# Attention per strip: eight image rows loaded singly, eight matmuls on the four column quarters, pooled rows stored once

## The chip, the cores and the metric

The kernel runs on one Trainium2 chip, on eight cores, one image each, in one launch. The cores exchange nothing. The metric is the device time of the slowest core, in microseconds (us).

## The reference, cut to what matters

Each image is 32 channels of 512 x 512 numbers in fp32. Two layers are computed; the change sits in the first.

```python
# layer 0, v = group_norm(x); each 2x2 block of v is scaled by a gate, then a 1x1 conv mixes channels
fs = conv1x1(concat([v * gate, v])) + conv_b
cm = jnp.max(fs, axis=1, keepdims=True)          # pooled over the 32 channels
ca = jnp.mean(fs, axis=1, keepdims=True)
att = conv7x7(concat([cm, ca]), convout_w)       # 2 planes in, 32 channels out, 'SAME'
x = x + sigmoid(att + convout_b) * fs
# layer 1: x = x + conv3x3(group_norm(x)) + bias
```

## The kernel before, in words

**Tiles.** An image is 64 tiles (`TILES`) of eight image rows. A tile stands in SBUF as `xt`: 128 partitions, which are four strips of two image rows (`SUB` = 4) times 32 channels, and 1024 numbers each (two rows of `W` = 512). A tile is 512 KB; 26 of the 64 fit (`XRING`), so 38 tiles (`STORED`) are written to `y_scratch` in DRAM during layer 0 and read back in layer 1.

**Four stages.** First all of x is read and its statistics are taken (L246, L638). Then a short stretch computes the scales of layer 0; in it ScalarE's queue also issues the DMAs that write zeros to `pooled_scratch` (L373). The third stage runs 73 steps over the tiles; the last is the 3x3 conv (L582), 32 phases of 32 x 32 matmuls on sixteen quadrants of the array.

**A step of the third stage.** In step n, TensorE mixes the channels of tile n (L482 and L500, 128 x 128 weights), transposes tile n-1 in eight blocks (L492) so that VectorE can take maximum and sum over channels (L715, L716), transposes these pooled rows (L510), and runs the attention conv of tile n-7 (L523). ScalarE copies the mixed tile to SBUF (L390), makes the gate (L400), copies the pooled rows of tile n-3 to `statT` and issues their store (L411, L234), and takes the sigmoid of tile n-8 (L422); VectorE multiplies (L733), GpSimd adds (L321). Each engine's order is written out by hand; semaphores join them.

**The attention conv.** The 7 x 7 conv over two planes is a matmul whose contraction runs over taps (image row, plane, dx). Its input `im` is read from `pooled_scratch` in DRAM, where each pooled row lies with a margin of zeros: seven reads, each shifted by one column, give the seven dx. Before, `pooled_scratch` holds every pooled row twice: copy 1 of image row h+1 stands right behind copy 0 of row h, so that one run of 1032 numbers (`TWO_ROWS`, 4128 bytes) covers an image row and the next. A tile needs `im` for two halves h, each of 4 image rows: nine window rows (`WIN7`) x 2 planes x 7 dx = 126 partitions (`TAPS`), loaded by a DMA of 112 partitions (`taps`, L258) and one of 14 (`last_taps`, L259). Matmul (r, h) has 64 output columns, two strips of 32 channels, and reads the run at offset 0 or `SROW`.

**Queues.** SP's queue issues, in the order of the steps, the four loads of `im` for a tile, a store of y and a load of x (each in four steps of five: `PACE`). `load_taps(n)` first waits for the store of pooled rows of tile n+1 (L253), then, as `im` has three slots (`IMRING`), for the attention matmuls of tile n-3 (L256). In the profile these waits are put down to L256 and to the issue at L258.

```python
pe.wait_ge(im_in[slot], 64 * (n // IMRING + 1))      # TensorE, ahead of L523
sp.wait_ge(att_done, n - IMRING + 1)                 # SP, ahead of L258
act.wait_ge(zeroed, 16 * -(-4 * SH // P))            # ScalarE, ahead of the first store L234
```

Of the kernel before, what the change touches and what calls it, by code (L numbers as in the profile page):

```python
# [15 lines left out]
ALU = mybir.AluOpType  # L16
# [4 lines left out]
P = 128  # L21
# [9 lines left out]


K7 = 7
WIN7 = K7 + 2
TAPS = WIN7 * 2 * K7
TAPS_8 = (WIN7 - 1) * 2 * K7
SROW = W + K7 + 1
TWO_ROWS = SROW + W
SH = H + K7 - 1


# [46 lines left out]
def build(nc, x, mlp_w, mlp_b, conv_wt, conv_b, att_wt, att_b, c3_wt, c3_b,  # L88
          ident_c, group_c, group_win_c, chscale_c, icentre_c, out):
    with ExitStack() as ctx:  # L90
        def sb(name, shape):
            return ctx.enter_context(nc.sbuf_tensor(name, shape, F32))
# [7 lines left out]

        pooled_d = nc.dram_tensor("pooled_scratch", (SH, 2, 2, SROW), F32, kind="Internal").ap()

        y_d = nc.dram_tensor("y_scratch", (STORED, P, N), F32, kind="Internal").ap()

# [9 lines left out]
        def att_banks(n):  # L116

            return ps_mix if n >= LAST_ATTS and (n - LAST_ATTS) % 2 == 0 else ps_att
# [5 lines left out]
        centre = sb("centre", [P, C])  # L124
        mix_w = sb("mix_w", [P, 2, P])
        mix_s = sb("mix_s", [P, 2, P])
        att_w = sb("att_w", [P, 64])
        att_s = sb("att_s", [P, 64])
        c3_w = sb("c3_w", [P, 3, 3, C])
        c3_s = sb("c3_s", [P, 3, 3, C])  # L130
        c3_f = sb("c3_f", [P, C])
# [20 lines left out]
        ot = mixed[:, 0:2 * OTRING, :].rearrange("p (s a) (b w) -> p s (a b) w", a=2, b=2)  # L152
        stat = sb("stat", [P, 2, STATS])
        statT = sb("statT", [STATS, 3, P])
        im = sb("im", [P, IMRING, 2, TWO_ROWS])
        bnx = sb("bnx", [P, TILES, 2, 6])
        gsum = sb("gsum", [P, TILES])
        ysq = sb("ysq", [P, TILES])
# [55 lines left out]
            tile = (GROUPS - 1 - f // 2) * GROUP + j  # L214
            return bass.AP(out.tensor, tile * P * N + f % 2 * C * N, [[N, C], [64 * N, 2], [1, N]])

        def pooled_rows(k, copy):

            row = k * ROWS + 3 - copy
            return bass.AP(pooled_d.tensor, (4 * row + copy) * SROW + 3, [[2 * SROW, 2 * ROWS], [1, W]])  # L220

        def taps(k, h):
            return bass.AP(pooled_d.tensor, (k * ROWS + 4 * h) * 4 * SROW,
                           [[2 * SROW, 2 * (WIN7 - 1)], [1, K7], [1, TWO_ROWS]])

        def last_taps(k, h):
            return bass.AP(pooled_d.tensor, (k * ROWS + 4 * h + WIN7 - 1) * 4 * SROW,
                           [[1, K7], [2 * SROW, 2], [1, TWO_ROWS]])  # L230

        def store_pooled(eng, n):
            for copy in range(2):
                eng.dma_start(pooled_rows(n, copy), statT[:, n % 3, :]).then_inc(pooled_out[n % 3], 16)  # L234

        block = ctx.enter_context(nc.Block())

# [1 line left out]
        @block.sync  # L239
        def _(sp):  # L240

            for i, n in enumerate(reversed(range(TILES))):

                if i >= XRING:
                    sp.wait_ge(bnx_done, i - XRING + 1)
                sp.dma_start(xt[:, n % XRING, :], x[n]).then_inc(x_in[n % XRING], 16)  # L246

            def load_taps(n):
                slot = n % IMRING


                for tile in ([0, 1] if n == 0 else [min(n + 1, TILES - 1)]):
                    sp.wait_ge(pooled_out[tile % 3], 32 * (tile // 3 + 1))  # L253

                if n >= IMRING:
                    sp.wait_ge(att_done, n - IMRING + 1)  # L256
                for h in range(2):
                    sp.dma_start(im[0:TAPS_8, slot, h, :], taps(n, h)).then_inc(im_in[slot], 16)  # L258
                    sp.dma_start(im[TAPS_8:TAPS, slot, h, :], last_taps(n, h)).then_inc(im_in[slot], 16)  # L259

            def store_y(n):
                slot = n % XRING

                sp.wait_ge(y_done, n + 1)
                sp.dma_start(y_d[n], xt[:, slot, :]).then_inc(y_out[slot], 16)

            def load_x(n):
                slot = n % XRING

                sp.wait_ge(y_out[slot], 16 * (n // XRING))  # L270
                sp.wait_ge(sq_done, n - XRING + 1)
                sp.dma_start(xt[:, slot, :], x[n]).then_inc(x_in[slot], 16)

            def load_y(k):
                slot = k % XRING

                sp.wait_ge(y_out[slot], 16 * (k // XRING + 1))

                held = k + XRING
                group = held // GROUP - (held % GROUP == 0)  # L280
                sp.wait_ge(c3_done, 2 * (GROUPS - group))
                sp.dma_start(xt[:, slot, :], y_d[k]).then_inc(y_in[slot], 16)

            for step in range(TILES + 2):

                taps_first = step >= TILES - 4
                if taps_first and step < TILES + 2:
                    load_taps(step - 2)
                for n in range(STORED):
                    if paced(LAG_STORE, n) == step:  # L290
                        store_y(n)
                    if paced(LAG_LOAD, n) == step:
                        load_x(n + XRING)
                if step >= 2 and not taps_first:
                    load_taps(step - 2)


            for k in reversed(range(STORED)):
                load_y(k)
# [28 lines left out]
        def _(act):  # L328
# [23 lines left out]
            for s in range(SUB):  # L352
                for part in range(2):
                    loads.append((mix_w[s * C:(s + 1) * C, part, s * C:(s + 1) * C],
                                  conv_wt[part * C:(part + 1) * C, :]))

            whole, below, row = K7 * 2 * K7, 2 * 2 * K7, 2 * K7
            loads.append((att_w[0:whole, 0:C], att_wt[:, :]))
            loads.append((att_w[below:TAPS_8, C:2 * C], att_wt[0:whole - row, :]))
            loads.append((att_w[TAPS_8:TAPS, C:2 * C],  # L360
                          att_wt[whole - row:whole, :].rearrange("(t d) c -> d t c", t=2)))
            for s in range(SUB):
                loads.append((c3_w[s * C:(s + 1) * C, :, :, :].rearrange("p a b o -> p (a b) o"),
                              c3_wt.rearrange("a b c o -> c (a b) o")))
# [2 lines left out]
                act.dma_start(dst, src).then_inc(weights_in, 16)  # L367

            act.wait_ge(bnx_done, TILES - 4)
            rows = pooled_d.rearrange("h t n w -> (h t n) w")  # L370
            for at in range(0, 4 * SH, P):
                m = min(P, 4 * SH - at)
                act.dma_start(rows[at:at + m, :], zeros[0:m, :]).then_inc(zeroed, 16)  # L373
            act.wait_ge(consts, 16 * SMALL_LOADS)

# [5 lines left out]
            for step in range(STEPS + 1):  # L381
                n = step - LAG_TR
                if 0 <= n < TILES:

                    act.wait_ge(mix_done, n + 1)

                    if n >= MRING:
                        act.wait_ge(y_done, n - MRING + 1)
                        act.wait_ge(sq_done, n - MRING + 1)
                    act.activation(mixed[:, n % MRING, :], ps_mix.rearrange("p a n -> p (a n)"),  # L390
                                   ACT.Identity, bias=px[:, 9:10]).then_inc(mixed_done, 1)
                n = step
                if n < TILES:

                    act.wait_ge(garg_done, n + 1)

                    if n >= 1:
                        act.wait_ge(prod_done, n)

                    act.activation(ps_gate.rearrange("p (j t) -> p j t", t=2),  # L400
                                   hmax[:, n % 2, :].rearrange("p (j t) -> p j t", t=1).broadcast_to([P, HW2, 2]),
                                   ACT.Sigmoid,
                                   bias=px[:, 7:8], scale=px[:, 6:7]).then_inc(gate_done, 1)
                n = step - LAG_STAT - 1
                if 0 <= n < TILES:

                    act.wait_ge(st_done, n + 1)

                    if n >= 3:
                        act.wait_ge(pooled_out[n % 3], 32 * (n // 3))  # L410
                    act.activation(statT[:, n % 3, :], ps_st, ACT.Copy).then_inc(statT_done, 1)  # L411

                    act.wait_ge(statT_done, n + 1)
                    if n == 0:
                        act.wait_ge(zeroed, 16 * -(-4 * SH // P))
                    store_pooled(act, n)
                n = step - LAG_SIG
                if 0 <= n < TILES:

                    act.wait_ge(att_done, n + 1)  # L420
                    att = att_banks(n).rearrange("p a n -> p (a n)")
                    act.activation(att, att, ACT.Sigmoid, bias=attb[:, :]).then_inc(sig_done, 1)  # L422
                n = step - LAG_ADD
                if 0 <= n < TILES:

                    act.wait_ge(y_done, n + 1)
                    act.activation(mixed[:, n % MRING, :], xt[:, n % XRING, :], ACT.Square, bias=px[:, 8:9],  # L427
                                   accum_out=ysq[:, n:n + 1]).then_inc(sq_done, 1)
# [25 lines left out]
        def _(pe):  # L454
# [17 lines left out]
            for step in range(STEPS):  # L472
# [39 lines left out]
                if 0 <= n < TILES:  # L512
# [6 lines left out]
                    elif n >= 1:  # L519
                        pe.wait_ge(gated, n)  # L520
                    for r in range(2):
                        for h in range(2):
                            last = pe.matmul(att_banks(n)[64 * h:64 * h + 64, r, :], att_s[0:TAPS, :],  # L523
                                             im[0:TAPS, slot, h, r * SROW:r * SROW + W], start=True, stop=True)
                    last.then_inc(att_done, 1)


# [61 lines left out]
        def _(dve):  # L589
# [44 lines left out]
            for i, n in enumerate(reversed(range(TILES))):  # L634
# [5 lines left out]
                if i == TILES // 2:  # L640
                    dve.wait_ge(consts, 16 * SMALL_LOADS)
                    dve.wait_ge(weights_in, 16 * WEIGHT_LOADS)

                    dve.tensor_scalar(att_s[:, :], att_w[:, :], chscale[:, 0:1], None, ALU.mult)\
                        .then_inc(weights_set, 1)
                    dve.tensor_scalar(twob[:, :], mlpb[:, :], 2.0, None, ALU.mult).then_inc(weights_set, 1)

# [136 lines left out]


SMALL_LOADS = 12
WEIGHT_LOADS = 2 * SUB + 3 + SUB


# [48 lines left out]
```

## Time and profile before

| | before |
|---|---|
| median of 2 runs | 986.66 us (984.66 to 988.66) |
| the profiled execution | 988.68 us |
| its span on the slowest core (core 1) | 986.1 us |
| spans of the eight cores | 968.3 to 986.1 us |
| TensorE busy over the span | 776.8 us (79%) |
| VectorE, ScalarE, GpSimd busy | 551.2, 311.8, 229.9 us |
| moved by DMA | 203.94 MB, 207 GB/s over the span |
| attention matmuls of the first tile and of the last start | 176.1 and 607.9 us |

The span runs from a core's first instruction to its last; the execution's own time is 2.6 us more than the span of its slowest core. A matmul of fp32 numbers is two records in the profile, so "x8" at L523 is the four matmuls of a tile. The DMA share is the busy share of a core's 16 DMA engines; q1 is the queue that SP issues on, q10 that of ScalarE.

### The profile page before, as it was taken

To read this page: it belongs to the slowest core of one execution; us is meant where nothing else is said; L and a number is where in the kernel's file an instruction comes from. 1 tells how busy PE (TensorE), PEld (TensorE's weight loads), DVE (VectorE), ACT (ScalarE), POOL (GpSimd) and SP (SyncE) were. 2 spreads that over 40 slices of the span, in tenths; PEclk is the share of its full clock that TensorE was granted. 3 is DMA by queue.
4 is the path that set the end of the run, shared out by engine and by line. 5 is a ranking of instruction groups with operands and counts; after the bars stand their busy time and mean duration, and the time that the engine had idled before them with its cause. 6 is when DMAs were issued, how large, how long until landed. Compare 5 with 4: busy or idle time off the path is not lost.

```text
span 986.1 us, 25118 instructions; the slowest of 8 cores (968.3 to 986.1 us)
## 1 busy us (share of the span) xinstructions
PE 776.8 (79%) x10852; PEld 375.7 (38%) x10852; DVE 551.2 (56%) x815; ACT 311.8 (32%) x423; POOL 229.9 (23%) x132
## 2 busy tenths in 40 slices
PE   0000067999979878889998986989898999999996
PEld 0000034444434333334433431544444545456563
DVE  5678868999978887978998973111111101111111
ACT  0000033566646554655665665000000101001010
POOL 0000022355535443544554455000000000000000
PEclk9999999999989999989999999989999999999999
DMA  8999703789999999999999875155555656654545
GB/s 258 317 337 336 288 17 96 205 245 274 251 268 260 256 261 258 246 264 272 261 278 266 211 196 137 46 152 173 173 173 173 175 172 195 182 164 94 126 97 122
DMA packets 70771, 203.94 MB, mean 207 GB/s; under 512 B 13039, under 2 KB 21487, under 8 KB 70663
## 3 DMA queue, kind: packets, MB, share of 16 engines
q1 hardware_dynamic: 44704, 159.92, 56.6%
q10 hardware_dynamic: 25959, 42.43, 16.1%
q8 instruction: 85, 1.39, 0.6%
q14 instruction: 23, 0.19, 0.1%
HBM read 140.33 MB, written 61.98 MB: 205 GB/s over the span
## 4 chain that ended last, share of the span: by engine, by line
PE 55%; DMA 27%; issue 5%; SPq 4%; ACT 3%; DVE 2%; ACTq 2%; POOLq 0%; POOL 0%; DVEq 0%
PE ps L582 34%; DMA im<-pooled_scratch 13%; DMA xt<-x_dram 8%; PE ps L482 6%; PE ps L500 6%; PE ps L523 6%; DMA pooled_scratch<-statT 6%; PE ps L492 3%; SPq L246 2%; ACTq L373 1%; ACTq L234 1%; SPq L258 1%; SPq L259 1%; ACT ps L422 1%; ACT mixed L390 1%
## 5 line engine op out<-in xcount | busy, mean ns | idle before, releaser
L582 PE MATMUL ps<-xt,c_s 32*32 32x511 f32 x8180 | 322.9, 606 | 22.0 <-issue 20.0
L582 PEld LDWEIGHTS ps<-xt,c_s 32*32 32x32 f32 x8180 | 164.1, 103 | 156.4 <-issue 79.3
L777 DVE TENSOR_SCALAR mixed<-ps,py 128x1024 f32<-128x1024 f32 x32 | 41.1, 1284 | 309.1 <-PE ps L582 309.1
L321 POOL TENSOR_TENSOR xt<-xt,mixed 128x1024 f32<-128x1024 f32 x64 | 150.5, 2352 | 221.1 <-DVE hmax L704 203.2
L523 PE MATMUL ps<-im,att_s 126*64 126x512 f32 x512 | 129.7, 629 | 41.1 <-DMA im<-pooled_scratch 39.0
L482 PE MATMUL ps<-xt,mix_s 128*128 128x512 f32 x256 | 131.4, 637 | 8.5 <-ACT mixed L390 8.5
L440 ACT ACTIVATE mixed<-ps,py 128x1024 f32<-128x1024 f32 x32 | 35.7, 1115 | 323.9 <-PE ps L582 323.9
L500 PE MATMUL ps<-prod,mix_s 128*128 128x512 f32 x256 | 123.0, 603 | 1.0 <-DVE prod L724 0.9
L309 POOL TENSOR_TENSOR vsum<-xt 128x512 f32<-128x512 f32 x64 | 81.5, 1274 | 163.4 <-DMA xt<-x_dram 114.7
L733 DVE SCALAR_TENSOR_TENSOR mixed<-mixed,ps 128x1024 f32<-128x1024 f32 x64 | 78.1, 1221 | 57.1 <-ACT ps L422 56.9
L390 ACT ACTIVATE mixed<-ps,px 128x1024 f32<-128x1024 f32 x64 | 71.4, 1115 | 105.3 <-PE ps L500 105.1
L422 ACT ACTIVATE ps<-ps,attb 128x1024 f32<-128x1024 f32 x64 | 69.6, 1088 | 101.3 <-issue 57.1
L638 DVE BATCH_NORM_STATS2 bnx<-xt 128x6 f32<-128x512 f32 x128 | 81.3, 683 | 32.0 <-DMA xt<-x_dram 31.5
L466 PE MATMUL ps<-px,group 128*128 128x1 f32 x2 | 0.6, 348 | 120.3 <-DVEq L603 120.3
L724 DVE SCALAR_TENSOR_TENSOR prod<-xt,px,ps 128x1024 f32<-128x1024 f32 x64 | 81.5, 1273 | 10.7 <-ACT ps L400 10.7
L482 PEld LDWEIGHTS ps<-xt,mix_s 128*128 128x128 f32 x256 | 45.2, 197 | 93.8 <-issue 93.8
L715 DVE TENSOR_REDUCE stat<-ps 128x32 f32<-128x1024 f32 x64 | 77.9, 1217 | 0.0
L716 DVE TENSOR_REDUCE stat<-ps 128x32 f32<-128x1024 f32 x64 | 77.7, 1213 | 0.0
L523 PEld LDWEIGHTS ps<-im,att_s 126*64 126x64 f32 x512 | 31.9, 139 | 115.8 <-issue 59.1
L427 ACT ACTIVATE mixed<-xt,px 128x1024 f32<-128x1024 f32 x64 | 72.9, 1140 | 5.0 <-POOL xt L321 5.0
L492 PEld LDWEIGHTS ps<-ident,mixed 128*128 128x128 f32 x512 | 59.5, 141 | 35.3 <-issue 34.3
L492 PE MATMUL ps<-ident,mixed 128*128 128x128 f32 x512 | 66.5, 273 | 0.1
(84 smaller groups left out, 407.7 us busy)
## 6 DMA issues: line engine op xcount, KB each, us to landing
im<-pooled_scratch SPq DMA_DIRECT2D x128, 451.5 KB
xt<-x_dram SPq DMA_DIRECT2D x102, 512.0 KB, 18.0
out_dram<-mixed ACTq DMA_DIRECT2D x128, 256.0 KB, 4.5
y_scratch<-xt SPq DMA_DIRECT2D x38, 512.0 KB, 16.8
xt<-y_scratch SPq DMA_DIRECT2D x38, 512.0 KB, 7.2
im<-pooled_scratch SPq DMA_DIRECT2D x128, 56.4 KB
pooled_scratch<-zeros ACTq DMA_DIRECT2D x16, 260.0 KB
pooled_scratch<-statT ACTq DMA_DIRECT2D x128, 32.0 KB, 7.4
```

The source lines that it names most:

```text
L309: pool.tensor_tensor(vsum[:, n % 2, :], xt[:, slot, 0:W], xt[:, slot, W:N], ALU.add)\
L321: pool.tensor_tensor(xt[:, slot, :], xt[:, slot, :], mixed[:, n % MRING, :], ALU.add)\
L390: act.activation(mixed[:, n % MRING, :], ps_mix.rearrange("p a n -> p (a n)"), ACT.Identity, bias=px[:, 9:10]).then_inc(mixed_done, 1)
L422: act.activation(att, att, ACT.Sigmoid, bias=attb[:, :]).then_inc(sig_done, 1)
L482: pe.matmul(ps_mix[:, r, :], mix_s[:, 1, :], xt[:, slot, r * W:(r + 1) * W], start=True, stop=False)
L492: last = pe.transpose(ps_tr[:, b // CH, b % CH * P:b % CH * P + P], mixed[:, n % MRING, b * P:(b + 1) * P], ident[:, :])
L500: last = pe.matmul(ps_mix[:, r, :], mix_s[:, 0, :], prod[:, n % 2, r * W:(r + 1) * W], start=False, stop=True)
L523: last = pe.matmul(att_banks(n)[64 * h:64 * h + 64, r, :], att_s[0:TAPS, :], im[0:TAPS, slot, h, r * SROW:r * SROW + W], start=True, stop= ...
L582: last = pe.matmul(to, w, rows, start=(at == 0), stop=(at == 8))
L638: last = dve.bn_stats(bnx[:, n, r, :], xt[:, slot, r * W:(r + 1) * W])
L724: dve.scalar_tensor_tensor(out=prod[:, new % 2, :].rearrange("p (r w) -> p r w", r=2), in0=xt[:, new % XRING, :].rearrange("p (r w) -> p r ...
L733: dve.scalar_tensor_tensor(out=mixed[:, n % MRING, :], in0=mixed[:, n % MRING, :], scalar=1.0, in1=att_banks(n).rearrange("p a n -> p (a n ...
```

## The change

`im` is now loaded per strip: for each of the four strips eight window rows (`IM_ROWS`) x 2 planes x 7 dx = 112 partitions of 512 numbers (2048 bytes), one DMA each. Eight matmuls of 32 output columns take the place of four of 64, each on the quarter of the array's columns that belongs to its strip; the two image rows of a strip use the same `im` with two weight sets (`att_w[:, r, :]`, shifted by one window row) instead of two offsets into it. Pooled rows are stored once, `pooled_scratch` has half the size, and half as many zeros are written.

```diff
-TAPS = WIN7 * 2 * K7
-TAPS_8 = (WIN7 - 1) * 2 * K7
+TAPS_ROW = 2 * K7
+IM_ROWS = K7 + 1
+TAPS = TAPS_8 = IM_ROWS * TAPS_ROW
-        im = sb("im", [P, IMRING, 2, TWO_ROWS])
+        im = sb("im", [P, IMRING, SUB, W])
-        def taps(k, h):
-            return bass.AP(pooled_d.tensor, (k * ROWS + 4 * h) * 4 * SROW,
-                           [[2 * SROW, 2 * (WIN7 - 1)], [1, K7], [1, TWO_ROWS]])
-
-        def last_taps(k, h):
-            return bass.AP(pooled_d.tensor, (k * ROWS + 4 * h + WIN7 - 1) * 4 * SROW,
-                           [[1, K7], [2 * SROW, 2], [1, TWO_ROWS]])
+        def pooled_rows(k):
+
+            return bass.AP(pooled_d.tensor, (k * ROWS + 3) * 2 * SROW + 3, [[SROW, 2 * ROWS], [1, W]])
+
+        def taps(k, s):
+
+            return bass.AP(pooled_d.tensor, (k * ROWS + 2 * s) * 2 * SROW, [[SROW, 2 * IM_ROWS], [1, K7], [1, W]])
         def store_pooled(eng, n):
-            for copy in range(2):
-                eng.dma_start(pooled_rows(n, copy), statT[:, n % 3, :]).then_inc(pooled_out[n % 3], 16)
+            eng.dma_start(pooled_rows(n), statT[:, n % 3, :]).then_inc(pooled_out[n % 3], 16)
...
-                for h in range(2):
-                    sp.dma_start(im[0:TAPS_8, slot, h, :], taps(n, h)).then_inc(im_in[slot], 16)
-                    sp.dma_start(im[TAPS_8:TAPS, slot, h, :], last_taps(n, h)).then_inc(im_in[slot], 16)
+                for s in range(SUB):
+                    sp.dma_start(im[0:TAPS, slot, s, :], taps(n, s)).then_inc(im_in[slot], 16)
...
-            for at in range(0, 4 * SH, P):
-                m = min(P, 4 * SH - at)
+            for at in range(0, 2 * SH, P):
+                m = min(P, 2 * SH - at)
                 act.dma_start(rows[at:at + m, :], zeros[0:m, :]).then_inc(zeroed, 16)
...
                     for r in range(2):
-                        for h in range(2):
-                            last = pe.matmul(att_banks(n)[64 * h:64 * h + 64, r, :], att_s[0:TAPS, :],
-                                             im[0:TAPS, slot, h, r * SROW:r * SROW + W], start=True, stop=True)
+                        for s in range(SUB):
+                            last = pe.matmul(att_banks(n)[s * C:(s + 1) * C, r, :], att_s[0:TAPS, r, :],
+                                             im[0:TAPS, slot, s, :], start=True, stop=True)
```

On SP's queue, in the middle of the third stage, this stands in a row before (112x1x1032 is the DMA `taps`, 14x1x1032 the DMA `last_taps`):

```order
L272 DMA xt<-x_dram 128x1024
L258 DMA im<-pooled_scratch 112x1x1032
L259 DMA im<-pooled_scratch 14x1x1032
L258 DMA im<-pooled_scratch 112x1x1032
L259 DMA im<-pooled_scratch 14x1x1032
L272 DMA xt<-x_dram 128x1024
L265 DMA y_scratch<-xt 128x1024
```

And now, at the same place:

```order
L262 DMA xt<-x_dram 128x1024
L255 DMA y_scratch<-xt 128x1024
L249 DMA im<-pooled_scratch 112x1x512 x4
L262 DMA xt<-x_dram 128x1024
L249 DMA im<-pooled_scratch 112x1x512 x4
```

There are still four loads for a tile, now of one shape; the order among tiles, x and y is as it was. On ScalarE's queue, from the zeros to the first store of pooled rows, this stands before:

```order
L373 DMA pooled_scratch<-zeros 128x520 x16
L373 DMA pooled_scratch<-zeros 24x520
L332 ACT_TABLE_LOAD
L332 ACTIVATE px<-px 128x1
...
L411 ACTIVATE statT<-ps 64x128
L234 DMA pooled_scratch<-statT 16x4x128 x2
```

And now:

```order
L360 DMA pooled_scratch<-zeros 128x520 x8
L360 DMA pooled_scratch<-zeros 12x520
L322 ACT_TABLE_LOAD
L322 ACTIVATE px<-px 128x1
...
L398 ACTIVATE statT<-ps 64x128
L225 DMA pooled_scratch<-statT 16x4x128
```

Eight DMAs fewer stand ahead of the root in L332, and one store per tile instead of two. On TensorE the row `L523 MATMUL ps<-im,att_s 64x512 x4` of each step becomes `L510 MATMUL ps<-im,att_s 32x512 x8`; nothing else moves there.

## Rows read from the trace of the kernel before

**Rows 1.** The page: its head, and its second part in 40 slices.

```profile
span 986.1 us, 25118 instructions; the slowest of 8 cores (968.3 to 986.1 us)
...
DMA  8999703789999999999999875155555656654545
```

**Rows 2.** Busy time of the engines by stretch, core 1.

```profile
176.00:235.00 59.00, 58.89 (x226) 25.61 (x225) 55.75 (x79) 37.03 (x52) 29.15 (x17) 1.00 0.85 240
235.00:560.00 325.00, 296.13 (x1106) 127.96 (x1106) 282.51 (x399) 187.27 (x265) 157.76 (x88) 0.97 0.98 259
622.00:980.00 358.00, 332.96 (x9218) 183.56 (x9217) 47.04 (x67) 35.67 (x32) 0.00 (x0) 0.98 0.53 150
```

**Rows 3.** The chain that ended last: start, duration, what; two attention convs in a row.

```profile
182.63 1.87 PE ps L523 x8
...
189.12 1.87 PE ps L523 x8
```

**Rows 4.** Who waited for whom from 240 to 560 us: total, times, longest.

```profile
PEld ps L523 <- DMA im<-pooled_scratch: 40.9, 21, 5.0
PE ps L523 <- DMA im<-pooled_scratch: 28.5, 16, 4.4
```

**Rows 5.** The same stretch, waits of SP's queue.

```profile
SPq L256 <- PE ps L523: 81.1, 33, 5.1
SPq L258 <- DMA pooled_scratch<-statT: 69.6, 35, 6.1
```

**Rows 6.** The chain from 300 to 400 us: one turn through a slot of im.

```profile
354.05 1.96 PE ps L523 x8
...
358.35 21.10 DMA im<-pooled_scratch
...
379.49 2.64 PE ps L523 x8
```

**Rows 7.** DMA from 240 to 540 us: packets, queues, issues by line.

```profile
DMA packets 27748, 78.27 MB, mean 261 GB/s; under 512 B 4177, under 2 KB 9414, under 8 KB 27728
q1 hardware_dynamic: 21182, 75.35, 93.7%
q10 hardware_dynamic: 6546, 2.69, 4.2%
im<-pooled_scratch SPq DMA_DIRECT2D x82, 451.5 KB
xt<-x_dram SPq DMA_DIRECT2D x33, 512.0 KB, 16.5
y_scratch<-xt SPq DMA_DIRECT2D x31, 512.0 KB, 17.3
```

**Rows 8.** DMA from 20 to 90 us, while x is read: SP's queue.

```profile
q1 hardware_dynamic: 6243, 22.73, 94.6%
```

**Rows 9.** DMA from 566 to 596 us, im with hardly any x or y: SP's queue.

```profile
q1 hardware_dynamic: 1635, 5.71, 73.2%
```

**Rows 10.** DMA from 700 to 900 us, the 3x3 conv: SP's queue.

```profile
q1 hardware_dynamic: 3970, 14.43, 22.2%
```

**Rows 11.** Instructions that touch pooled_scratch: durations in ns, min/median/max.

```profile
L234 ACTq DMA_DIRECT2D pooled_scratch<-statT x128: 524/567/1644, 148.9 to 588.8; - x128
L258 SPq DMA_DIRECT2D im<-pooled_scratch x128: 572/587/1396, 157.4 to 600.4; - x128
L259 SPq DMA_DIRECT2D im<-pooled_scratch x128: 755/767/1712, 158.1 to 601.0; - x128
```

**Rows 12.** Timeline around the scales of layer 0.

```profile
111.39 11.96 ACTq L373 DMA_DIRECT2D pooled_scratch<-zeros  x17
122.09 0.16 DVE L616 TENSOR_SCALAR px<-ps 128x1 f32<-128x1 f32 x1 [0.68 <-PE ps L468]
123.44 1.28 ACT L332 ACT_TABLE_LOAD   x1 [123.44 <-issue]
```

**Rows 13.** Timeline of TensorE in the 3x3 conv: sixteen records in 0.84 us.

```profile
889.41 0.84 PE L582 MATMUL ps<-xt,c_f 32*32 32x512 f32 x16
```

More of the change, by code:

```diff
@@ L33 @@
 K7 = 7
-WIN7 = K7 + 2
-TAPS = WIN7 * 2 * K7
-TAPS_8 = (WIN7 - 1) * 2 * K7
+TAPS_ROW = 2 * K7
+IM_ROWS = K7 + 1
+TAPS = TAPS_8 = IM_ROWS * TAPS_ROW
 SROW = W + K7 + 1
-TWO_ROWS = SROW + W
 SH = H + K7 - 1
@@ L98, in sems @@
             return [sem(f"{name}{i}") for i in range(n)]
-        pooled_d = nc.dram_tensor("pooled_scratch", (SH, 2, 2, SROW), F32, kind="Internal").ap()
+        pooled_d = nc.dram_tensor("pooled_scratch", (SH, 2, SROW), F32, kind="Internal").ap()
         y_d = nc.dram_tensor("y_scratch", (STORED, P, N), F32, kind="Internal").ap()
@@ L126, in build @@
         mix_s = sb("mix_s", [P, 2, P])
-        att_w = sb("att_w", [P, 64])
-        att_s = sb("att_s", [P, 64])
+        att_w = sb("att_w", [P, 2, C])
+        att_s = sb("att_s", [P, 2, C])
         c3_w = sb("c3_w", [P, 3, 3, C])
@@ L215, in out_rows @@
             return bass.AP(out.tensor, tile * P * N + f % 2 * C * N, [[N, C], [64 * N, 2], [1, N]])
-        def pooled_rows(k, copy):
-            row = k * ROWS + 3 - copy
-            return bass.AP(pooled_d.tensor, (4 * row + copy) * SROW + 3, [[2 * SROW, 2 * ROWS], [1, W]])
-        def taps(k, h):
-            return bass.AP(pooled_d.tensor, (k * ROWS + 4 * h) * 4 * SROW,
-                           [[2 * SROW, 2 * (WIN7 - 1)], [1, K7], [1, TWO_ROWS]])
-        def last_taps(k, h):
-            return bass.AP(pooled_d.tensor, (k * ROWS + 4 * h + WIN7 - 1) * 4 * SROW,
-                           [[1, K7], [2 * SROW, 2], [1, TWO_ROWS]])
+        def pooled_rows(k):
+            return bass.AP(pooled_d.tensor, (k * ROWS + 3) * 2 * SROW + 3, [[SROW, 2 * ROWS], [1, W]])
+        def taps(k, s):
+            return bass.AP(pooled_d.tensor, (k * ROWS + 2 * s) * 2 * SROW, [[SROW, 2 * IM_ROWS], [1, K7], [1, W]])
         def store_pooled(eng, n):
-            for copy in range(2):
-                eng.dma_start(pooled_rows(n, copy), statT[:, n % 3, :]).then_inc(pooled_out[n % 3], 16)
+            eng.dma_start(pooled_rows(n), statT[:, n % 3, :]).then_inc(pooled_out[n % 3], 16)
         block = ctx.enter_context(nc.Block())
@@ L252, in load_taps @@
                 for tile in ([0, 1] if n == 0 else [min(n + 1, TILES - 1)]):
-                    sp.wait_ge(pooled_out[tile % 3], 32 * (tile // 3 + 1))
+                    sp.wait_ge(pooled_out[tile % 3], 16 * (tile // 3 + 1))
                 if n >= IMRING:
                     sp.wait_ge(att_done, n - IMRING + 1)
-                for h in range(2):
-                    sp.dma_start(im[0:TAPS_8, slot, h, :], taps(n, h)).then_inc(im_in[slot], 16)
-                    sp.dma_start(im[TAPS_8:TAPS, slot, h, :], last_taps(n, h)).then_inc(im_in[slot], 16)
+                for s in range(SUB):
+                    sp.dma_start(im[0:TAPS, slot, s, :], taps(n, s)).then_inc(im_in[slot], 16)
             def store_y(n):
@@ L355, in _ @@
                                   conv_wt[part * C:(part + 1) * C, :]))
[L357 to L361, printed above, removed]
+            for r in range(2):
+                loads.append((att_w[r * TAPS_ROW:r * TAPS_ROW + K7 * TAPS_ROW, r, :], att_wt[:, :]))
             for s in range(SUB):
@@ L369, in _ @@
             act.wait_ge(bnx_done, TILES - 4)
-            rows = pooled_d.rearrange("h t n w -> (h t n) w")
-            for at in range(0, 4 * SH, P):
-                m = min(P, 4 * SH - at)
+            rows = pooled_d.rearrange("h t w -> (h t) w")
+            for at in range(0, 2 * SH, P):
+                m = min(P, 2 * SH - at)
                 act.dma_start(rows[at:at + m, :], zeros[0:m, :]).then_inc(zeroed, 16)
@@ L409, in _ @@
                     if n >= 3:
-                        act.wait_ge(pooled_out[n % 3], 32 * (n // 3))
+                        act.wait_ge(pooled_out[n % 3], 16 * (n // 3))
                     act.activation(statT[:, n % 3, :], ps_st, ACT.Copy).then_inc(statT_done, 1)
@@ L414, in _ @@
                     if n == 0:
-                        act.wait_ge(zeroed, 16 * -(-4 * SH // P))
+                        act.wait_ge(zeroed, 16 * -(-2 * SH // P))
                     store_pooled(act, n)
@@ L642, in _ @@
                     dve.wait_ge(weights_in, 16 * WEIGHT_LOADS)
-                    dve.tensor_scalar(att_s[:, :], att_w[:, :], chscale[:, 0:1], None, ALU.mult)\
+                    dve.tensor_scalar(att_s[:, :, :], att_w[:, :, :], chscale[:, 0:1], None, ALU.mult)\
                         .then_inc(weights_set, 1)
@@ L786 @@
 SMALL_LOADS = 12
-WEIGHT_LOADS = 2 * SUB + 3 + SUB
+WEIGHT_LOADS = 2 * SUB + 2 + SUB
 def kernel(x, L0_conv_mlp_w, L0_conv_mlp_b, L0_conv_conv_w, L0_conv_conv_b, L0_conv_convout_w,
```

## The prediction

> **What bounds the kernel now.** I read the page first. Its second part shows the DMA engines busy at nine tenths through most of the first stage and again through slices 9 to 22 [rows 1]; the change touches only the attention conv's input, so the stage to look at is the third, which ends near 620 us. The busy times by stretch split it in two. From 176 to 235 us TensorE is busy for 58.89 of 59 us and the DMA share is 0.85; from 235 to 560 us TensorE is busy for 296 of 325 us and the DMA share is 0.98 [rows 2]. The 3x3 conv after 622 us has a DMA share of 0.53 and keeps its work. So TensorE sets the pace early and the transfers set it afterwards.
>
> The pace of each is to be had. In the first part two attention convs start at 182.63 and 189.12 us, 6.49 us apart, with no gap on TensorE [rows 3]: that is TensorE's own price of a tile. From 240 to 540 us there are 82 issues of the large load of im, two per tile, so 41 tiles in 300 us: 7.32 us a tile [rows 7]. The 0.83 us between the two is TensorE waiting, mostly ahead of L523 for im, 28.5 us in 16 waits and 40.9 us on the weight side, which overlap [rows 4]. SP's queue is no source of it by itself: it sits waiting for L523 (81.1 us) and for the pooled rows (69.6 us) [rows 5], and a load of im takes 21.1 us from issue to landing, with a full queue ahead of it [rows 6].
>
> **The change part by part.** First the transfers, in engine-us (one of 16 engines busy for one us). From 240 to 540 us SP's queue takes 93.7% of 300 x 16, 4498 engine-us, for 75.35 MB [rows 7]: 59.7 per MB, 246 ns for a run of 4128 bytes. The x and y part of it can be priced apart. In the 3x3 conv runs of 4096 bytes cost 22.2% of 200 x 16 for 14.43 MB, 202 ns each [rows 10]. At that price the 64 x and y DMAs (33 + 31, 128 runs each) take 1655 engine-us, and im is left with 2843: 69.3 per tile, 275 ns for each of its 252 runs. The stretch in which im moves nearly alone gives 73.2% of 30 x 16 for 5.71 MB, 254 ns a run [rows 9], so im is dearer than x even alone.
>
> After the change a tile takes 448 runs of 2048 bytes, 0.92 MB where it was 1.04 MB. No row shows a run of 2048 bytes. The nearest rows are on both sides: a store of pooled rows, 64 runs of 512 bytes and 16 completions, costs 4.2% of 4800 over 2.69 MB, that is 82 stores, 2.46 engine-us each, 38 ns a run at most [rows 7]; and im's 246 to 275 ns at 4128 bytes. The straight line between them gives 126 to 139 ns at 2048, so 56.6 to 62.1 engine-us for a tile, a saving of 5.4 to 7.2 against 62.0 and 69.3. One store of pooled rows goes as well: 2.46. Together 7.9 to 9.7 engine-us, 0.49 to 0.60 us of all sixteen. I take 0.55. A tile then asks 7.32 - 0.55 = 6.77 us of the transfers, still above TensorE's 6.49, so the transfers stay the bound and the whole 0.55 counts: over 325 / 7.32 = 44.4 tiles it is 24.4 us. The 9 tiles before 235 us gain nothing. Bounds of this term: if a tile falls to TensorE's 6.49, 37 us are gained; the other end is the rival on small runs, below.
>
> The Trainium skill, "DMA: Bandwidth & Descriptors", section "Why small descriptors are slow", has a fixed price of some three beats of 32 bytes per packet, which speaks against shorter runs. By it 448 x (2048 + 96) stands to 252 x (4128 + 96) as 0.90 where the bytes alone give 0.88; as an estimate that takes 0.08 us from the gain of a tile, 3.6 us in all.
>
> TensorE: L523 becomes 16 records of 32 columns where there were 8 of 64, in 1.87 us [rows 3]. Four quarters side by side need as many rounds as two halves did. That quarters do run side by side is in the 3x3 conv, where 16 records, each some 0.59 us long, lie within 0.84 us [rows 13]. So I take nothing for it. The upper bound is the 3x3 conv's own mean: 332.96 us for 9218 records of a sixteenth of the array [rows 2], 36.1 ns, times 4 for a quarter and times 16 is 2.31 us, 0.44 more than now. The weight loads run beside the matmuls as before.
>
> Issues: a tile's loads cost SP's queue 2 x (0.587 + 0.767) = 2.71 us and will cost 2.35 us if all are like L258, 3.07 if like L259 [rows 11]; with 7 us a tile and SP mostly waiting, neither counts. ScalarE's queue loses one issue of 0.57 us a tile, which brings the pooled rows, the sigmoid and what follows a little forward; hidden behind TensorE's other work, worth nothing until the last tile. There the missing issue, 12% fewer bytes and a shorter row of issues stand on the path: 1.5 us.
>
> Head of the third stage: 17 issues of zeros hold ScalarE's queue for 11.96 us until 123.4, while VectorE's last step ahead of the root ends at 122.25 [rows 12]. Nine issues at 0.70 us end near 117.7, and the root then waits for VectorE: a gain of 1.2 us, not of 5.6.
>
> Sum: 24.4 + 1.2 + 1.5 = 27 us. With the two needs only 0.28 us apart, stalls of either side (up to 5 us each [rows 4]) no longer disappear in the other's slack; I give back 3 us, and get 24. The profiled execution took 988.68 us, so 964.7; it stands 2.0 us above the median of the runs, so the forecast for the median is 963 us. The other cores start from lower spans and shrink by as much, so core 1 stays the slowest.
>
> **The rivals.** (a) Short runs carry a price of their own. im's run costs 275 ns where x's costs, at best, 94.6% of 70 x 16 for 22.73 MB, 191 ns [rows 8]. If the 84 ns between them belong to each run and not to its bytes (overlapping, unaligned reads from one small region), a run of 2048 costs 96 + 84 = 180 ns: 80.6 engine-us a tile against 69.3, less 2.46, +8.9, 0.55 us a tile and 24 us in all: 1010 us, slower. It decides from 160 ns a run (448 x 160 = 69.3 + 2.46); 2% slower needs 176. For it: im is dear even when it moves alone [rows 9]. Against it: the 512-byte runs at 38 ns, though these are writes.
>
> (b) The transfers are not the bound, the turn through im's three slots is: L523, issue, 21.1 us of landing, L523 again, 25.4 us for three tiles [rows 6]. If the landing time stays, the tile stays at 7.3 us and only head and tail are won: 984 us. Against it: a share of 0.98 [rows 2] says that the landing time is a queue, and queues shrink with bytes.
>
> (c) The load of 14 partitions uses few engines. The 27748 packets have 4177 under 512 bytes, which are completions; 16 for each of 82 large loads, 64 x and y DMAs and 82 stores make 3648, and 529 over 82 small loads is 6.5, so about seven engines with two runs each [rows 7]. If it is always the same seven, each carries 18 runs of im and 12.5 of x and y a tile where the other nine carry 14 and 12.5; afterwards all carry the like of 14. The fullest engine's work falls by 13%, the tile to 6.4 us, below TensorE's 6.49. TensorE sets the pace: 37 + 3 us gained, 947 us. Against it: nine idle engines would lower the mean share by some 7%, and it is 0.98. The Trainium skill, "DMA: Bandwidth & Descriptors", section "Why a DMA increments its semaphore by 16 and not by 1", says that a copy uses as many engines as divide both sides' slowest dimensions, and the lowest-numbered ones; by that rule it is always the same seven.
>
> (d) The quarters overlap no better than the mean of the 3x3 conv: TensorE's tile is 6.93, 0.39 us gained on 44.4 tiles and 0.44 lost on 9: -17 + 4 - 3, 971 us. If only two of four overlapped, L523 would double, 8.36 us a tile, +63 us, 1050 us; rows 13 speak against it.
>
> **How the numbers follow.** Two executions of the kernel differ by 4 us, so 2%, about 20 us, is what a measurement of it can tell from no change; the limits are 967 and 1006. Forecast (955 to 970): 0.36. (c) 947: 0.13. (d) 971 and what lies between it and the forecast: 0.10. (b) 984, with a small loss or gain about it: 0.20. (a) from 992 to 1015: 0.19, of which two thirds beyond 1006; (d) with halves only: 0.02. Faster by over 2%: 0.36 less a little, plus 0.13, 0.46. Slower by over 2%: 0.16. Within: 0.38. The range from 945 to 1008 leaves out the far end of (a) and little else.
>
> **What would show it.** im's loads as runs of 2048 bytes at 126 to 139 ns, the tile from 240 to 540 us at 6.8 us, the DMA share still above 0.9, waits of L523 for im down by more than half, L523's records still 1.87 us a tile, the root at 122.3 us. A tile above 7.3 us with fewer bytes moved would prove (a); landing times near 21 us with a share near 0.85 would prove (b); TensorE busy throughout proves (c). The prediction fails most easily at the price of a 2048-byte run, which no row shows.

## Result and profile after

The changed kernel takes 952.4 us (median of 11 runs, 947.18 to 1028.24) beside 986.51 us for the kernel before (10 runs, 979.78 to 1045.24): ratio 0.9667, 95% interval 0.9629 to 0.9704. Its profiled execution took 951.85 us, on core 1, again the slowest. The 952.4 us lie inside the range forecast (945 to 1008 us), but below the stretch given for the forecast itself (955 to 970 us). (Runs in which one die was slowed, the highest times of each kernel among them, are left out of every ratio here, and e9, with one run left, has none.)

The page of the changed kernel, its head and the busy share of the DMA engines in 40 slices, answers to [rows 1]:

```profile
span 949.6 us, 26069 instructions; the slowest of 8 cores (934.9 to 949.6 us)
...
DMA  8999711589999899999999761456556566535444
```

Busy time by stretch, core 1, as [rows 2] (the third stage now ends 32 us earlier):

```profile
176.00:235.00 59.00, 59.00 (x300) 25.52 (x299) 56.96 (x81) 36.80 (x52) 30.05 (x17) 1.00 0.82 199
235.00:540.00 305.00, 297.13 (x1496) 126.76 (x1498) 288.06 (x409) 190.45 (x271) 162.22 (x91) 0.98 0.96 263
```

TensorE was busy for 91% of the long stretch and is now busy for 97%. The chain that ended last, which ran on core 1 mostly through loads of im and stores of pooled rows, now runs through TensorE for about three quarters of the stage. Two attention convs in a row, as in [rows 3], late in it:

```profile
409.99 1.85 PE ps L510 x16
411.84 1.91 PE ps L469 x4
413.76 0.87 PE ps L479 x8
414.63 1.72 PE ps L487 x4
416.35 0.11 PE ps L497
416.46 1.85 PE ps L510 x16
```

That is 6.47 us a tile, and L510 costs 1.85 us with its sixteen records where L523 cost 1.87 with eight. Waits from 240 to 540 us, as in [rows 4] and [rows 5] (total, times, longest):

```profile
PEld ps L510 <- DMA im<-pooled_scratch: 10.7, 5, 4.5
PE ps L510 <- DMA im<-pooled_scratch: 7.9, 4, 3.9
...
SPq L249 <- DMA pooled_scratch<-statT: 56.9, 29, 3.8
SPq L247 <- PE ps L510: 33.6, 24, 3.2
```

TensorE's wait for im fell from 28.5 to 7.9 us. Core 1 waits the longest; the other cores wait 0.9 to 4.4 us in the same stretch. DMA from 240 to 500 us, where core 1 still had x and y traffic, as in [rows 7]:

```profile
DMA packets 31583, 68.72 MB, mean 264 GB/s; under 512 B 4055, under 2 KB 6487, under 8 KB 31560
q1 hardware_dynamic: 28520, 67.19, 94.1%
q10 hardware_dynamic: 3040, 1.25, 2.1%
im<-pooled_scratch SPq DMA_DIRECT2D x155, 224.0 KB, 7.8
xt<-x_dram SPq DMA_DIRECT2D x31, 512.0 KB, 11.5
y_scratch<-xt SPq DMA_DIRECT2D x30, 512.0 KB, 11.7
```

155 loads are 38.75 tiles, 6.71 us a tile where the same count gave 7.32 before. SP's queue takes 94.1% of 260 x 16 engine-us, 101.0 per tile (109.7 before), and ScalarE's 2.3 (4.9 before). The 61 x and y DMAs at the same 202 ns a run as in the prediction leave 135 ns for a run of 2048 bytes; the single DMA records of the trace give 135 to 138 ns on each core.

Around the scales, as in [rows 12]:

```profile
115.63 5.90 ACTq L360 DMA_DIRECT2D pooled_scratch<-zeros  x9
126.33 0.16 DVE L603 TENSOR_SCALAR px<-ps 128x1 f32<-128x1 f32 x1 [0.68 <-PE ps L455]
126.63 1.28 ACT L322 ACT_TABLE_LOAD   x1 [126.63 <-DVEq L604]
```

ScalarE is free at 121.5 us, and its table load for the root now waits for VectorE's step.

### The profile page after: what moved, and what is told of

It is laid out like the page before. It is cut to its first block, busy times and chain, and to the rows that moved or that the text cites. A ratio compares the mean times of both kernels' runs of the same rounds, so it can differ in the third digit from the quotient of the medians.

```text
span 949.6 us, 26069 instructions; the slowest of 8 cores (934.9 to 949.6 us)
## 1 busy us (share of the span) xinstructions
PE 762.4 (80%) x11364; PEld 370.3 (39%) x11364; DVE 549.5 (58%) x815; ACT 310.4 (33%) x423; POOL 230.7 (24%) x132
## 4 chain that ended last, share of the span: by engine, by line
PE 72%; DMA 14%; issue 4%; SPq 4%; DVE 3%; ACT 2%; POOL 1%; POOLq 0%; DVEq 0%; ACTq 0%
PE ps L569 35%; PE ps L469 11%; PE ps L510 10%; PE ps L487 10%; DMA xt<-x_dram 10%; PE ps L479 5%; DMA im<-pooled_scratch 4%; SPq L249 2%; SPq L237 2%; DVE bnx L625 1%; DMA pooled_scratch<-statT 1%; ACT mixed L377 1%; POOL xt L311 1%; PE ps L497 1%; DVE px L589 0%
## 5 line engine op out<-in xcount | busy, mean ns | idle before, releaser
L569 PE MATMUL ps<-xt,c_s 32*32 32x511 f32 x8180 | 317.1, 600 | 23.7 <-issue 21.7
L510 PE MATMUL ps<-im,att_s 112*32 112x512 f32 x1024 | 128.0, 619 | 15.0 <-DMA im<-pooled_scratch 13.5
L469 PE MATMUL ps<-xt,mix_s 128*128 128x512 f32 x256 | 129.3, 628 | 8.5 <-ACT mixed L377 8.5
L487 PE MATMUL ps<-prod,mix_s 128*128 128x512 f32 x256 | 120.6, 593 | 0.9 <-DVE prod L711 0.9
L479 PE MATMUL ps<-ident,mixed 128*128 128x128 f32 x512 | 66.4, 273 | 0.0
L510 PEld LDWEIGHTS ps<-im,att_s 112*32 112x32 f32 x1024 | 27.3, 111 | 90.6 <-issue 68.8
```

Source lines behind the costliest of these rows:

```text
L469: pe.matmul(ps_mix[:, r, :], mix_s[:, 1, :], xt[:, slot, r * W:(r + 1) * W], start=True, stop=False)
L479: last = pe.transpose(ps_tr[:, b // CH, b % CH * P:b % CH * P + P], mixed[:, n % MRING, b * P:(b + 1) * P], ident[:, :])
L487: last = pe.matmul(ps_mix[:, r, :], mix_s[:, 0, :], prod[:, n % 2, r * W:(r + 1) * W], start=False, stop=True)
L510: last = pe.matmul(att_banks(n)[s * C:(s + 1) * C, r, :], att_s[0:TAPS, r, :], im[0:TAPS, slot, s, :], start=True, stop=True)
L569: last = pe.matmul(to, w, rows, start=(at == 0), stop=(at == 8))
```

## Experiments

The stage and the tile are taken from one trace of each kernel in the same way: the third stage is the time from the start of the first attention matmul to that of the last, the tile the mean pace from the mix of tile 16 to that of tile 54, both the median of the eight cores. The time is the median of all runs; the ratio is to the kernel before on the same chip (984.1 us for e1 to e4, 991.1 us for e5 to e8, 974.3 us for e9 to e12).

The stage leaves out the 3x3 conv, whose clock varies, but it doesn't correct for the chip: the one trace of the kernel before was not taken beside the experiments. The span of the median core shows how far apart that puts them: in the kernel before it is 976.6 us in that trace, and on average 969.5, 967.0 and 961.4 us in its runs beside e1 to e4, e5 to e8 and e9 to e12. So a stage 5 to 10 us shorter than 425.6 shows nothing by itself, and the ratio decides. The pace of 6.47 us a tile is not touched by this: the changed kernel, e7 and e8 all show it.

| kernel | third stage us | tile us | time us | ratio (95%) |
|---|---|---|---|---|
| before | 425.6 | 7.21 | 986.5 | 1 |
| changed | 392.6 | 6.58 | 952.4 | 0.967 (0.963 to 0.970) |
| e1 short runs, in before | 424.9 | 7.23 | 996.9 | 1.015 (1.004 to 1.026) |
| e2 last load on 16 engines, in before | 424.7 | 7.14 | 987.1 | 1.003 (0.998 to 1.008) |
| e3 copy not stored, in before | 407.9 | 6.81 | 965.9 | 0.982 (0.973 to 0.992) |
| e4 no last load, in before | 401.2 | 6.69 | 965.7 | 0.979 (0.971 to 0.987) |
| e5 second store, in changed | 423.0 | 7.22 | 988.7 | 1.006 (0.999 to 1.012) |
| e6 four slots, in before | 416.8 | 6.97 | 989.2 | 1.003 (0.995 to 1.011) |
| e7 four slots, in changed | 389.5 | 6.47 | 956.4 | 0.972 (0.958 to 0.986) |
| e8 pace 4:3, in changed | 389.5 | 6.47 | 953.9 | 0.974 (0.961 to 0.988) |
| e9 second store late, in changed | 407.5 | 6.89 | 975.5 | none |
| e10 copy late, in before | 418.9 | 7.11 | 978.9 | 1.004 (1.000 to 1.007) |
| e11 ScalarE delay, in changed | 404.5 | 6.73 | 967.3 | 0.989 (0.979 to 0.999) |
| e12 not stored, delay, in before | 403.8 | 6.72 | 961.3 | 0.987 (0.983 to 0.990) |

**e1.** The large load of each half as two loads of 2048-byte runs:

```diff
-                    sp.dma_start(im[0:TAPS_8, slot, h, :], taps(n, h)).then_inc(im_in[slot], 16)
+                    for r in range(2):
+                        sp.dma_start(im[0:TAPS_8, slot, h, r * SROW:r * SROW + W], taps(n, h, r))\
+                            .then_inc(im_in[slot], 16)
```

> The kernel before, with the 112-partition load of each half issued as two loads of 2048-byte runs at the two offsets that the matmuls read: the same bytes within 1%, 448 + 28 runs of im per tile where there were 252. If a run has no price of its own beyond some 10 ns (its bytes decide; 137 ns a run, as in the changed kernel's trace): 984 to 994 us. If each run carries the 84 ns of the rival on short runs (180 ns): 448 x 180 + 28 x 268 ns = 88 engine-us against 68, 1.3 us a tile, about 1040 us.

The third stage is the same within 1 us with 476 runs where there were 252, as far as the traces can be compared: a run has no price of its own near the 84 ns of the rival, which asked for about 1040 us. The single records give 131 to 136 ns a run. The kernel as a whole took 1.5% longer (0.4 to 2.6%), just beyond the 994 us expected. In its trace the time lies behind the last attention matmul (379 us on the median core, 372 before), where the instructions are the same; in the 3x3 conv the profiled execution had a granted clock of 0.90, with 1.00 in the third stage (core 0, the columns of [rows 2]):

```profile
240.00:540.00 300.00, 285.15 (x1075) 122.63 (x1074) 275.32 (x386) 183.46 (x258) 154.12 (x86) 1.00 0.99 273
630.00:960.00 330.00, 314.48 (x8231) 174.92 (x8203) 42.29 (x58) 32.37 (x29) 0.00 (x0) 0.90 0.53 153
```

Why it was 0.90 is open; no run ties it to the edit.

**e2.** The load of 14 partitions as one of 16, from 16 different rows. Only its place and size matter; the ninth window row gets wrong numbers.

```diff
-            return bass.AP(pooled_d.tensor, (k * ROWS + 4 * h + WIN7 - 1) * 4 * SROW,
-                           [[1, K7], [2 * SROW, 2], [1, TWO_ROWS]])
+            return bass.AP(pooled_d.tensor, (k * ROWS + 4 * h + 1) * 4 * SROW,
+                           [[2 * SROW, 16], [1, TWO_ROWS]])
```

> The kernel before, with the 14-partition load replaced by one of 16 partitions from 16 different rows (16 runs on 16 engines instead of 14 runs on about seven; it fetches the wrong taps for the ninth window row, so the output is not the reference's). Bytes rise by 0.8%. If the load's few engines are what holds the tile up (balance): a fall towards TensorE's pace, 950 to 965 us. If the bytes decide: 986 to 990 us.

The load does reach more engines: the 4-byte completions rise from 104 to 121 a tile. The time does not change. Balance among the engines was not what held the tile up.

**e3.** Pooled rows stored once in the kernel before (`for copy in range(1)`, and 16 for 32 in the waits).

> The kernel before, with the second copy of the pooled rows not stored (its half of the scratch keeps zeros, so odd image rows of the attention conv are computed on zeros). If a store costs what its packets take, 2.46 engine-us: 0.15 us a tile, 6 to 8 us less, 978 to 981 us. If its short writes also slow the reads of the same region, or its issue on ScalarE's queue counts: 965 to 975 us.

The tile is 0.40 us shorter, not 0.15. The DMA records between the mixes of tiles 16 and 54 say where: the store's own runs fall from 4.4 to 2.1 engine-us a tile, but im's 252 runs fall too, from 260 to 251 ns (65.6 to 63.3 engine-us), and those of x and y by 0.5. Together 5.1 engine-us, 0.32 us on sixteen engines. The edit also lets the pooled rows land sooner: SP's wait for them, from 240 to 540 us on core 1, falls from 66.4 to 28.4 us. How much of the gain is that wait no run takes apart; e10, below, speaks against much of it.

**e4.** The `last_taps` loads left out, and the matmuls on 112 partitions.

> The kernel before, with the 14-partition loads and the ninth window row left out (the 7x7 conv lacks that row's taps). If the bytes decide: 28 runs of 268 ns less, 0.47 us a tile, about 20 us, 965 to 969 us. If balance decides, and the transfers fall below TensorE's pace: 948 to 955 us, the same as for the 16-partition load.

The tile is 0.52 us shorter and the stage 24 us, of which the ratio confirms 20: the price of 28 runs (0.47 us a tile) and a little from x and y, whose runs cost 202 ns where they cost 210. Read with e2, it was the bytes that counted, not the engines they sat on. The changed kernel moves e4's bytes of im within 1% and e3's one store. The two stages together would give 42 us, the two ratios 38; TensorE's pace in every tile, as in e8, gives 36; the changed kernel's stage is 33 us shorter.

**e5.** In the changed kernel a second store of the same rows, to a tensor that nothing reads:

```diff
-            eng.dma_start(pooled_rows(n), statT[:, n % 3, :]).then_inc(pooled_out[n % 3], 16)
+            for d in (pooled_d, second_d):
+                eng.dma_start(pooled_rows(n, d), statT[:, n % 3, :]).then_inc(pooled_out[n % 3], 16)
```

> The changed kernel, with a second store of the pooled rows per tile put back, into a DRAM tensor that nothing reads. If a store costs only its own packets (2.3 engine-us, 0.15 us a tile), the transfers stay near TensorE's pace: 953 to 957 us. If it also makes the runs beside it dearer, as leaving it out of the kernel before suggested (0.35 us a tile): 6.8 us a tile, 962 to 970 us.

Both expectations were too small: the whole gain is gone, for 32 KB a tile. The chain of this kernel from 300 us on (core 4: start, duration, what) shows something that the changed kernel's chains don't show, a loop between ScalarE and VectorE in which TensorE takes no part:

```profile
324.48 0.70 issue
325.46 0.53 ACTq L228
326.02 2.09 ACTq L228
328.15 1.10 ACT ps L412
329.52 0.90 issue
330.50 0.60 DVE vmax L675
331.90 0.44 DVE hmax L694
332.38 0.70 issue
333.37 0.53 ACTq L228
333.92 2.11 ACTq L228
336.08 1.10 ACT ps L412
```

The loop is: gate (L390), pooled rows to SBUF, first issue 0.53 us, second issue 2.1 us, sigmoid (L412), VectorE's product with it and the maxima of the next tile, gate again. It takes 7.9 us here. From the sigmoid's start to the next gate's every core takes 4.22 to 4.25 us on average and 4.19 at the least, so the loop has next to no slack on any of them; in the changed kernel that stretch takes 4.9 to 5.0 us. The loop is e5's bound in most tiles, at 6.84 to 7.41 us a tile by core. The second issue alone, in ns (min/median/max, cores 4 and 1); from 250 to 520 us it averages 1.0 to 1.6 us by core:

```profile
L228 ACTq DMA_DIRECT2D second_scratch<-statT x64: 526/728/2582, 152.5 to 583.1; - x64
...
L228 ACTq DMA_DIRECT2D second_scratch<-statT x64: 526/1010/3301, 148.6 to 587.3; - x64
```

**e9** moves that issue behind the sigmoid, out of the loop, with a semaphore of its own.

```diff
                     act.activation(att, att, ACT.Sigmoid, bias=attb[:, :]).then_inc(sig_done, 1)
+                n = step - LAG_STAT - 1
+                if 0 <= n < TILES:
+                    act.dma_start(pooled_rows(n, second_d), statT[:, n % 3, :]).then_inc(second_out[n % 3], 16)
```

> The changed kernel with the unread second store back, but issued on ScalarE's queue behind the sigmoid of the step instead of ahead of it, and with a semaphore of its own, so that SP's loads don't wait for it. The bytes and runs are those of e5. If the second store costs by its transfers: 985 to 990 us, as e5. If it costs by its issue (1.0 to 1.6 us of ScalarE's queue between the gate and the sigmoid, in a loop ScalarE, VectorE, ScalarE once a step): 952 to 960 us.

About half comes back: the stage takes 407.5 us, between 392.6 and 423.0. (Cores 0 and 1 had a granted clock of 0.96 and 0.95; cores 2 to 7, at 0.98 to 0.99, give 402 to 412 us.) What is won is the issue's place and SP's wait for the second landing, which the edit took away together. What is left, 0.31 us a tile, goes with dearer transfers, as im's runs cost 142 ns where they cost 135 in the changed kernel. The traces of e5, e9 and the changed kernel were not taken side by side, so the halves are rough.

**e11** adds to the changed kernel only time on ScalarE, a copy in the place of the second issue:

```diff
                     store_pooled(act, n)
+                    act.activation(spare[:, :].rearrange("p (r w) -> p r w", r=2),
+                                   zeros[:, 0:W].rearrange("p (r w) -> p r w", r=1).broadcast_to([P, 2, W]), ACT.Copy)
```

> The changed kernel with a copy of 128 x 1024 numbers of SBUF on ScalarE (about 1.1 us) in the place of the second issue; no transfer is added. If the loop of ScalarE and VectorE is what e5 lengthened: a tile takes 6.8 to 7.1 us, 970 to 985 us. If e5's loss was transfers or SP's wait for the second landing: 952 to 956 us.

The time is a little below the forecast for the loop and far above the other; by the ratio, 0.989 where the changed kernel has 0.967, two thirds of the gain are gone with no transfer added. The copy's cost, and two attention convs in a row:

```profile
L405 ACT ACTIVATE spare<-zeros 128x1024 f32<-128x1024 f32 x39 | 41.2, 1057 | 23.5 <-ACT statT L399 23.5
```

```profile
312.42 1.85 PE ps L513 x16
...
319.15 1.85 PE ps L513 x16
```

On ScalarE of the same core, the gate, the sigmoid and the next gate:

```profile
306.86 0.78 ACT L388 ACTIVATE ps<-hmax,px 128x512 f32<-128x512 f32 x1
...
309.40 1.07 ACT L412 ACTIVATE ps<-ps,attb 128x1024 f32<-128x1024 f32 x1
...
313.58 0.78 ACT L388 ACTIVATE ps<-hmax,px 128x512 f32<-128x512 f32 x1
```

A tile takes 6.73 us on all eight cores: 2.54 from gate to sigmoid, and 4.19 from there to the next gate, the least that e5 has too. In the changed kernel gate to sigmoid takes 1.56 us. So the loop itself takes 1.56 + 4.19 = 5.75 us, and TensorE's 6.47 hides up to 0.72 us more in it.

**e10 and e12** ask the same of the kernel before: the copy's store behind the sigmoid, and e3 with a copy of 128 x 512 on ScalarE in its place.

> The kernel before with the store of copy 1 issued behind the sigmoid; all transfers as before. If in that kernel too the issue's place costs (the loop ScalarE, VectorE, ScalarE takes some 7.0 us a step with both issues in it): 968 to 978 us. If the transfers' work is its bound: 984 to 990 us, or a little more, since the copy lands later.

> The kernel before with copy 1 not stored, as e3 (966 us there), and a copy of 128 x 512 numbers on ScalarE (0.6 to 0.8 us) in the place of its issue. If e3's 17 us came from the issue's time in the loop: 980 to 986 us. If they came from the transfers (packets, slower reads beside them, the later landing): 965 to 970 us. Odd image rows of the attention conv are computed on zeros, as in e3.

In the kernel before the second issue averages 0.73 to 0.91 us in the same stretch, and sigmoid to gate takes 4.53 to 4.75 us: the loop has 0.3 to 0.6 us of slack behind the transfers. e10's ratio is 1.004 (1.000 to 1.007), so taking the issue out of the loop won nothing; its stage is 7 us shorter than 425.6, but spans on this chip are shorter too (961.4 us against 976.6), so that shows nothing. SP's wait for the pooled rows fell there too, from 66.4 to 42.0 us on core 1, and bought no time either. e12's copy takes 0.63 us, and its ratio, 0.987, agrees with e3's 0.982 within their intervals. So e3's gain came in the main from the transfers; up to a few us of it may be the issue's. In the changed kernel, with the second issue kept, the loop would have been the bound (e5).

**e6, e7.** `XRING = 25`, `IMRING = 4`, in the kernel before and in the changed one.

> The kernel before with four slots of im instead of three, paid for with one slot of x (25 instead of 26, so one tile more is stored and read back, about 1 us of traffic in each of two stages). If the turn through the three slots holds the tile up: the loads start a tile earlier, and the tile falls towards 6.5 us, 950 to 965 us. If the transfers' work is the bound: 984 to 990 us.

> The changed kernel with four slots of im and 25 of x. The few waits for im that are left on the slowest core (15 us of TensorE's idle time ahead of the attention conv) come where the queue is fullest. If a deeper buffer rides them out: 943 to 950 us. If they are a lack of transfer rate: 951 to 955 us.

In the kernel before the ratio is 1.003 (0.995 to 1.011): a fourth slot wins nothing that shows, and the transfers' work is the bound. The stage is 9 us shorter than 425.6, but so are spans on this chip (967.0 against 976.6). In the changed kernel all cores but one come to 6.47 to 6.52 us a tile.

**e8.** `PACE = 4, 3` in the changed kernel.

> The changed kernel with y stored and x loaded in three steps of four instead of four of five. The transfers' work per tile in the third stage falls by 0.05 x 1 MB, about 0.17 us, below TensorE's 6.47 us, and the stage with x and y traffic becomes three steps longer. If the slower cores' waits are a lack of rate: 945 to 950 us. If a late x load now holds the last tiles: above 955 us.

All eight cores run at TensorE's 6.47 us a tile. On core 5:

```profile
240.00:540.00 300.00, 299.27 (x1525) 129.16 (x1524) 293.65 (x415) 195.33 (x278) 166.28 (x93) 1.00 0.90 265
```

e7 and e8 take 3 us from the stage, which is less than their runs on the chip can tell; neither is shown to be faster than the changed kernel. Beyond them TensorE and VectorE (293.65 of 300 us) would have to do less.

## Why the prediction was right, and where it was off

- **The bound and its pace.** Right. Transfers at 7.3 us a tile stood over TensorE's 6.49: e3 and e4 (fewer bytes, shorter tile) and e2 and e6 (balance and a fourth slot change nothing) bear it out.
- **A run of 2048 bytes at 126 to 139 ns.** Right: 135 to 138 measured. im's engine time fell from 65.6 to 60.1 engine-us a tile by the records between the mixes of tiles 16 and 54, 5.5, the lower end of the 5.4 to 7.2 forecast.
- **The store, 2.46 engine-us or 0.15 us a tile: this term was mis-sized.** Leaving it out gives 0.40 us (e3). It was priced by its own packets, but beside it every run of im was 9 ns dearer. x and y's runs got cheaper in the changed kernel as well, from 210 to 191 ns, 4.1 engine-us a tile, though that may be a result of the lighter traffic rather than a saving of its own.
- **The gain of a tile, 0.55 us.** Counted by loads, as the prediction did, core 1 won 0.61 us, 7.32 to 6.71; the median of the cores fell from 7.21 to 6.58, five of the eight within 0.12 us of TensorE's 6.47. So the tile came out between the forecast's 6.77 and rival (c)'s 6.49. (c)'s time, 947 us, is nearer to the measured 952.4 than the forecast's 963, but its cause is out (e2); the time alone would not have told the two apart.
- **Where core 1's span of 986.1 us lost 36.5.** From the first attention conv to the last tile's mix (576.89 before, 550.34 now) it won 28 us where 24.4 were forecast. The 3 us given back for stalls of two near-equal needs were not lost. Behind the start of the last attention conv the span is 4.5 us shorter (378.2 before, 373.7 now), in work that the change doesn't touch; the prediction counted nothing there, and this part is chance as far as the record shows. The medians differ by 34 us, where 24 were forecast.
- **The tail, 1.5 us: too small.** From the last tile's mix to the last attention conv core 1 took 31.0 us (576.89 to 607.9) and now takes 25.5 (550.34 to 575.88). The tail moves im for seven tiles and was priced for one; that this is the reason is argued, not shown.
- **The head, 1.2 us: the wait was right, the gain doesn't show.** The root's table load begins 0.14 us behind VectorE's step, where it began 1.19 us behind it before, held by the zeros [rows 12]. But VectorE's step came at 126.33 us where 122.09 stood before, so the root did not begin at 122.3 us, and the first attention conv of core 1 starts at 177.6 us where it started at 176.1.
- **TensorE's eight matmuls at no cost.** Right, 1.85 us; rival (d) is out.
- **"ScalarE's queue loses one issue of 0.57 us a tile ... worth nothing until the last tile."** Right for the kernel before (e10), at 0.57 or at the 0.73 to 0.91 it averages there. But the step looked for the cover in TensorE's work and did not add up the loop of 5.75 us in which the issue stands. With the shorter runs alone and both stores kept, nothing would have been won, judging by e5.
- **Rival (a), short runs:** out (e1). **(b), three slots:** out (e6). **(c), few engines:** the count of about seven engines fits, and by the Trainium skill, "DMA: Bandwidth & Descriptors", section "Why a DMA increments its semaphore by 16 and not by 1", it is always the same ones; no run here shows which. Spreading that load over sixteen changed nothing (e2). **The packet overhead** in the Trainium skill, "DMA: Bandwidth & Descriptors", section "Why small descriptors are slow": the estimate of 3.6 us is below what e1 could tell; no run here shows it.

## What to carry to other kernels

Price a small transfer by leaving it out, not by its packets: 32 KB of 512-byte writes a tile cost 0.40 us of a stage bound by transfers, where their own packets explain 0.15. Before calling an instruction hidden, add up the loop it stands in, here gate, issue, sigmoid, product, gate: the next bound may be some tenths of a us away, and a change that lifts the first bound puts it on the path. Halving the length of runs from 4 KB to 2 KB cost the third stage nothing here; bytes and writes were what counted. And before reading a few us from a trace, look what the unchanged kernel takes on that chip: here the span of its median core differed by up to 15 us.

## What the runs showed of the hardware

A second DMA issue on ScalarE's queue took longer than the first's 0.53 us: from 250 to 520 us 0.73 to 0.91 us on average by core in the kernel before and 1.0 to 1.6 in e5, up to 3.5 us. With the sigmoid between the two it took 0.59 to 0.70 us in e10 and 0.96 to 1.17 in e9. The number of im's runs on SP's queue does not explain this: e1 has 476 of them a tile, more than e5's 448, and 0.82 to 0.94 us. What does is open. SP's own issues of im in the changed kernel vary too, while ScalarE's store, one a tile, doesn't (ns, min/median/max):

```profile
L249 SPq DMA_DIRECT2D im<-pooled_scratch x256: 541/590/3813, 158.2 to 571.0; - x128
L225 ACTq DMA_DIRECT2D pooled_scratch<-statT x64: 525/526/619, 150.4 to 561.2; - x64
```
